# Scattering rows to expert regions inside the batch loop, and expert passes written out

## What was changed

Every batch now finds the places of its own rows: a product with a triangular table ranks them, running fill counts per expert are kept, and five indirect transfers write the rows into a region of DRAM per expert, one behind another. The region's beginning is padded with ones at setup, its end in the placing stage. The placing stage keeps only the tables, the padding and the last part of the output's load; most loads go into the last batch's block. The passes are written out in one block of 72 without a loop. The up product is done with the weights still (four products whose result is already turned), so that the turn back falls away; its bias moves into a maximum with minus c1 and into c2 (relu(x + c1) = max(x, -c1) + c1). ScalarE copies each pass's up weights to a fixed place. Eight tiles at a time are stored as they become final. The scheduler's estimate for one step ("more") goes from 4.0 to 2.0.

```diff
-XT_RING = 3
+XT_RING = 4
+STORE = 8
-        step(f, "all", 4.0, "more", after=[(DVE, "flag")], takes=[("more", 2)], ends=["more"])
+        step(f, "all", 2.0, "more", after=[(DVE, "flag")], takes=[("more", 2)], ends=["more"])
-        step(b, DVE, 1.4, "xs", after=[(DVE, "route", 1)])
         step(b, DVE, 0.4, "OH", after=[(DVE, "route", 1)])
-        step("out", SP, 0.3, "rows_out", after=[(DVE, "xs")], lag=3)
+        step(b, DVE, 0.8, "xs", after=[(DVE, "route", 1)])
+        step(b, PE, 0.4, "rank", after=[(DVE, "OH")], takes=[("rank", 1)])
+        step(b, DVE, 2.2, "places", after=[(PE, "rank")], ends=["rank"])
+        step(b, POOL, 6.8, "scatter", after=[(DVE, "places"), (DVE, "xs")], lag=3)
...
+                for e in range(E):
+                    sp.dma_start(x_bins[e * BIN:e * BIN + ROWS, :], ones[:]).then_inc(loaded, 16)
...
+                    def scatter():
+                        pool.wait_ge(place_ready, 1)
+                        pool.wait_ge(xs_ready, 1)
+                        for t in range(NT):
+                            w = TW if t < NT - 1 else LAST
+                            g.indirect_dma_start(out=x_bins, out_offset=bass.IndirectOffsetOnAxis(ap=place_u[0:w, t:t + 1], axis=0),
+                                                 in_=xn[0][0:w, t, 0:D], in_offset=None).then_inc(scattered, 16)
+                    if back:
+                        pool.wait_ge(scattered, by * (16 * NT) + 16 * NT)
...
+                    def rank():
+                        pe.wait_ge(oh_now, 1)
+                        wait_free(pe, "rank")
+                        now = OH[:].rearrange("p t e -> p (t e)")
+                        mm(P1("rank")[0:TW, 0:NT * E], before[:], now, start=True, stop=True)
+                        mm(P1("rank")[:, NT * E:2 * NT * E], ones[0:TW, :], now, start=True, stop=True).then_inc(FULL("rank"), 1)
...
+                    def places():
+                        link(V.tensor_copy(ahead[:, 0, :], fill[:]))
+                        for t in range(NT - 1):
+                            link(V.tensor_tensor(ahead[:, t + 1, :], ahead[:, t, :], many[:, t, :], ALU.add))
+                        link(V.tensor_tensor(fill[:], ahead[:, NT - 1, :], many[:, NT - 1, :], ALU.add))
+                        V.tensor_tensor(ahead[0:TW], ahead[0:TW], before_me, ALU.add).then_inc(READ("rank"), 1)
+                        wait_read(dve, "rank")
+                        link(V.tensor_tensor(ahead[0:TW], ahead[0:TW], OH[:], ALU.mult))
+                        link(V.tensor_reduce(place_f[:], ahead[0:TW], AX_X, ALU.add))
+                        V.tensor_copy(place_u[:], place_f[:]).then_inc(place_ready, 1)
...
-                for n in range(B * NT):
-                    w = TW if n % NT < NT - 1 else LAST
-                    g.indirect_dma_start(out=x_sorted, out_offset=bass.IndirectOffsetOnAxis(ap=pos_u[0:w, n:n + 1], axis=0),
-                                         in_=xall[0:w, n // NT, D * (n % NT):D * (n % NT) + D], in_offset=None).then_inc(scattered, 16)
...
+                for e in range(E):
+                    end = sp.value_load(end_tab[0:1, e:e + 1], min_val=0, max_val=E * BIN - ROWS)
+                    sp.dma_start(x_bins[bass.ds(end, ROWS), :], ones[:]).then_inc(pads_written, 16)
...
-        with nc.Fori(0, PASSES) as q:
+        with nc.Block() as passes:
...
+                    elif lo + 2 * STORE <= whole and i >= lo + STORE + E + XT_RING:
+                        sp.wait_ge(y_added, lo + STORE - 1 + E)
+                        sp.dma_start(rows_out[lo * ROWS:(lo + STORE) * ROWS, :].rearrange("(t p) d -> p t d", p=ROWS),
+                                     y_sum[:, lo:lo + STORE, :]).then_inc(out_stored, 16)
...
+                    for c in range(FC):
+                        last = mm(ps[0][:, i % 2, ROWS * c:ROWS * c + ROWS], w1_now[:, i % 2, 128 * c:128 * c + 128], xtT[:, i % 2, :],
+                                  start=True, stop=True)
-                    def turn_up(i):
...
+                        A(w1_now[:, i % 2, :], w1f[:, bass.ds(e * (FC * 128), FC * 128)], ACT.Copy).then_inc(w1_ready, 1)
...
-                            V.tensor_tensor(up_b[:, i % 2, :], ps[0][:, i % 2, :], c1f[:, bass.ds(e * (FC * 128), FC * 128)],
-                                            ALU.add).then_inc(up_ready, 1)
+                        V.tensor_tensor(upT[:, i % 2], ps[0][:, i % 2, :].rearrange("p (c n) -> p c n", c=FC),
+                                        minus_c1[:, bass.ds(e * FC, FC)].unsqueeze(2).broadcast_to([128, FC, ROWS]), ALU.max).then_inc(upT_ready, 1)
```

More of the change, by code:

```diff
@@ L353, in fusion_kernel @@
     PAIRED = SORTED + E - 1
[L354 to L356 removed]
+    PP = PAIRED
+    BIN = ROWS + B * N + ROWS
     def sb(name, shape, dt=F32):
@@ L439, in fusion_kernel @@
         ex = sb("ex", [128, T])
-        OH = sb("OH", [TW, B * NT, E])
+        OH = sb("OH", [TW, NT, E])
+        fill = sb("fill", [128, E])
+        bin_row = sb("bin_row", [128, E])
+        ahead = sb("ahead", [128, NT, E])
+        place_f = sb("place_f", [TW, NT])
+        place_u = sb("place_u", [TW, NT], U32)
+        c1T = sb("c1T", [128, E, FC])
+        minus_c1 = sb("minus_c1", [128, E * FC])
         tidx8 = sb("tidx8", [SW, 4, 8], U32)
@@ L488, in fusion_kernel @@
         xnT.append(cut(BACK + 4 * N * TH_RING, D, T))
[L490 to L495, removed]
+        c2_s, y_sum = cut(0, ROWS, E, D), cut(E * D, ROWS, SORTED, D)
+        at = E * D + SORTED * D
+        over, gt, part, own = [cut(at + E * a, 128, E, n) for a, n in ((0, SORTED), (SORTED, PP), (SORTED + PP, PP), (SORTED + 2 * PP, PP))]
+        w1_now = cut(at + E * (SORTED + 3 * PP), 128, 2, FC * 128)
         xt = xb[:, 0:XT_RING * D].rearrange("p (a c) -> p a c", a=XT_RING)
         xtT, y_row = [xb[:, (XT_RING + i) * D:(XT_RING + i + 2) * D].rearrange("p (a c) -> p a c", a=2) for i in (0, 2)]
[L498 to L505, removed]
+        upT = xb[:, (XT_RING + 4) * D:(XT_RING + 4 + 2 * FC) * D].rearrange("p (a c n) -> p a c n", a=2, c=FC)
+        tables = xb[:, (XT_RING + 4 + 2 * FC) * D:]
+        tile_no = tables[:, 0:SORTED]
+        pair_no, pair_e, pair_t, pair_lo, pair_hi, pair_at, mask, real = [tables[:, SORTED + PP * i:SORTED + PP * i + PP] for i in range(8)]
+        assert SORTED + 8 * PP <= RES * RES - (XT_RING + 4 + 2 * FC) * D
         total = sb("total", [128, E])
@@ L513, in fusion_kernel @@
         shift = sb("shift", [128, E])
-        over = cut(at + SORTED * D + B * NT * D, 128, E, SORTED)
+        turned_sum = sb("turned_sum", [128, E])
         row_no = sb("row_no", [128, 1])
[L516 to L522, removed]
+        e_tab = sb("e_tab", [1, PP], I32)
+        t_tab = sb("t_tab", [1, PP], I32)
+        at_tab = sb("at_tab", [1, PP], I32)
+        end_tab = sb("end_tab", [1, E], I32)
         ps = [ctx.enter_context(nc.psum_tensor(f"ps{i}", [128, 2, 512], F32)) for i in range(4)]
@@ L545, in fusion_kernel @@
         batch_sems = range(full[0].num, dve_link.num + 1)
-        now_ready = sem("now_ready")
+        scattered = sem("scattered")
         xt_in = [sem(f"xt_in{i}") for i in range(XT_RING)]
-        xt_full, xtT_ready = sem("xt_full"), sem("xtT_ready")
-        up_full, up_ready, upT_full, upT_ready = sem("up_full"), sem("up_ready"), sem("upT_full"), sem("upT_ready")
+        xt_full, xtT_ready, w1_ready = sem("xt_full"), sem("xtT_ready"), sem("w1_ready")
+        up_full, upT_ready = sem("up_full"), sem("upT_ready")
         y_full, y_read, y_added = sem("y_full"), sem("y_read"), sem("y_added")
-        pass_sems = range(now_ready.num, y_added.num + 1)
-        loaded, setup_done, zeroed, x0_in = sem("loaded"), sem("setup_done"), sem("zeroed"), sem("x0_in")
+        loaded, setup_done, zeroed, ones_made, x0_in = sem("loaded"), sem("setup_done"), sem("zeroed"), sem("ones_made"), sem("x0_in")
         vcT_full, tables_ready, box0_step = sem("vcT_full"), sem("tables_ready"), sem("box0_step")
-        place_full, place_step, pos_ready = sem("place_full"), sem("place_step"), sem("pos_ready")
-        xall_in, last_loaded, pads_zero, iotas = sem("xall_in"), sem("last_loaded"), sem("pads_zero"), sem("iotas")
-        scattered, tables_made, out_stored = sem("scattered"), sem("tables_made"), sem("out_stored")
+        place_step, ends_ready, c2_full = sem("place_step"), sem("ends_ready"), sem("c2_full")
+        last_loaded, pads_zero, pads_written, iotas = sem("last_loaded"), sem("pads_zero"), sem("pads_written"), sem("iotas")
+        tables_made, out_stored, weights_in = sem("tables_made"), sem("out_stored"), sem("weights_in")
+        rows_out = out.rearrange("b t d -> (b t) d")
+        whole = B * N // ROWS
+        rest = B * N - whole * ROWS
+        EARLY = (B - 1) * N // ROWS
         def box_sum(i, step):
@@ L605, in _ @@
                     sp.dma_start(w1b[32 * dj:32 * dj + K, :], tW1[D + dj:D + K * K:K, :]).then_inc(loaded, 16)
-                N_LOADS[0] = 16 * (len(loads) + K)
```

(183 more changed lines are left out.)

151 lines of the change are left out of this document (35 added, 116 removed).

## The computation

```python
h = h + _L1_attn_ref(_layernorm(h), ...)
xf = _layernorm(h).reshape(-1, d)
probs = jax.nn.softmax(xf @ Wg + bg, axis=-1)
pmax, routes = jnp.max(probs, axis=-1), jnp.argmax(probs, axis=-1)
xs = xf * pmax[:, None]
for e in range(E):
    hid = jax.nn.relu(xs @ W1[e] + b1[e])
    y = hid @ W2[e] + b2[e]
    out_tok = jnp.where((routes == e)[:, None], y, out_tok)
h = h + out_tok[jnp.argsort(routes)].reshape(b, s, d)
```

## The kernel as it stood

| what | us |
|---|---|
| median of three runs | 5711.81 |
| profiled execution, its own time | 5735.75 |
| span of the profiled execution | 5734.0 |
| TensorE busy | 5071.7 (88%) |
| ScalarE busy | 3824.9 (67%) |
| VectorE busy | 3159.0 (55%) |
| GpSimd busy | 1198.3 (21%) |
| end of the last batch's block, in the span | 5322 |
| TensorE busy in 5400 to 5450 us | 0.00 of 50 |
| TensorE busy in 5500 to 5550 us | 37.10 of 50, granted clock 0.86 |
| TensorE busy in 5600 to 5650 us | 47.13 of 50, granted clock 0.98 |

### Its profile

The page is one execution under the profiler, slowest core; times in us unless marked ns, Lnnn a source line. Parts: engine busy times, 40 slices in busy tenths (PEclk is TensorE's granted clock), DMA queues, the critical chain, the costliest instruction groups (busy, mean ns, idle before and its releaser), DMA issues. The chain is left out here.

```text
span 5734.0 us, 114280 instructions
## 1 busy us (share of the span) xinstructions
PE 5071.7 (88%) x44079; PEld 3099.1 (54%) x44079; DVE 3159.0 (55%) x9310; ACT 3824.9 (67%) x6225; POOL 1198.3 (21%) x989
## 2 busy tenths in 40 slices
PE   5798999999999999999999999999999999976076
PEld 2355565646565555656564656555565656552044
DVE  4556574757565665656475756566565647320233
ACT  1215868687785968686868778595858686868022
POOL 2212213040312131220304031213122030300500
PEclk8579999999999999999999999999999999987588
DMA  2000000000000000000000000000000000010401
GB/s 86 16 16 16 16 6 30 5 16 18 18 16 20 16 20 16 20 16 6 31 5 16 18 18 16 20 16 20 16 20 16 6 31 5 2 34 1 108 20 47
DMA packets 69876, 120.97 MB, mean 21 GB/s; under 512 B 10959, under 2 KB 55867, under 8 KB 62907
## 3 DMA queue, kind: packets, MB, share of 16 engines
q1 hardware_dynamic: 66235, 109.02, 5.8%
q0 software_dynamic: 3072, 4.27, 0.3%
HBM read 62.16 MB, written 17.01 MB: 14 GB/s over the span
## 5 line engine op out<-in xcount | busy, mean ns | idle before, releaser
L1260 ACT ACTIVATE arena<-K,Q 128x518 f32<-128x518 f32 x4160 | 2683.4, 719 | 334.8 <-PE ps L1142 212.2
L1142 PE MATMUL ps<-arena,wasel 128*32 128x259 f32 x16640 | 1162.0, 402 | 83.2 <-ACT arena L1260 76.6
L1436 DVE BATCH_NORM_STATS2 tally<-arena 104x6 f32<-104x259 f32 x2560 | 918.9, 417 | 492.4 <-ACT arena L1207 491.8
L1207 ACT ACTIVATE arena<-ps,ntau 104x518 f32<-104x518 f32 x1280 | 816.5, 690 | 463.0 <-PE ps L901 376.9
L811 POOL TENSOR_TENSOR arena<-arena 104x518 f32<-104x518 f32 x640 | 739.7, 1177 | 1343.8 <-DVE arena L1544 1342.1
L1142 PEld LDWEIGHTS ps<-arena,wasel 128*32 128x32 f32 x16640 | 468.4, 112 | 664.2 <-issue 244.8
L901 PE MATMUL ps<-arena 64*104 64x259 f32 x5120 | 752.7, 412 | 83.6 <-ACT arena L1207 49.2
L1544 DVE TENSOR_SCALAR arena<-ps 104x518 f32<-104x518 f32 x640 | 416.3, 692 | 537.4 <-PE ps L1046 533.6
L901 PEld LDWEIGHTS ps<-arena 64*104 64x104 f32 x5120 | 423.7, 172 | 381.1 <-issue 255.3
L796 POOL TENSOR_TENSOR rstd<-vare,neg_half 104x5 f32<-104x5 f32 x64 | 75.1, 1173 | 2456.8 <-DVE vare L1353 2456.8
L1118 PE MATMUL ps<-w,arena 128*104 128x128 f32 x5120 | 581.7, 273 | 0.0
(11 more groups left out here) (261 smaller groups left out, 4485.0 us busy)
## 6 DMA issues: line engine op xcount, KB each, us to landing
xb<-in_x SPq DMA_DIRECT2D x17, 2048.0 KB, 7.8
arena<-arena SPq DMA_DIRECT2D x32, 1040.0 KB, 5.8
xb<-x_sorted SPq DMA_DIRECT2D x72, 64.0 KB, 1.8
x_rows<-xn SPq DMA_DIRECT2D x16, 260.0 KB
arena<-x_rows SPq DMA_DIRECT2D x1, 4160.0 KB
w<-in_L_ffn_W SPq DMA_DIRECT2D x2, 2048.0 KB, 8.5
w<-in_L_ffn_W SPq DMA_DIRECT2D x16, 256.0 KB, 6.9
out<-arena SPq DMA_DIRECT2D x1, 4096.0 KB, 16.0
```

The costliest lines, as they stand in the source:

```text
L1142: last = mm(ps[LOGITS][32 * g:32 * g + 32, c, 0:HALF], wasel[:, m, :], th[:, n % TH_RING, N * g + HALF * c:N * g + HALF * c + HALF], start ...
L1207: A(halves(R[:, n % RING_R, :]), P(key)[0:TW, :, 0:HALF], ACT.Relu, bias=ntau[:, hd, t:t + 1]).then_inc(READ(key), 1)
L1260: made = A(th[:, n % TH_RING, N * g:N * g + N], K2[:, 0:N], ACT.Tanh, bias=Q2[:, i:i + 1])
L1436: last = V.bn_stats(tally[:, hh, t, c, :], R[:, slot, HALF * c:HALF * c + HALF])
```

## Forecast, written ahead of the run

It took the serial tail behind the last batch, and whether new per-batch work ends before its block, to set the time: 5712 - 108 - 44 - 13 + 16 + 15 + 4 = 5582, say 5580 us, range 5525 to 5625.

## Measured

Change in run time: -1.2%.

The changed kernel takes 5635.61 us, median of 4 runs (5631.45 to 5654.83), against 5707.28 us of the kernel before (5700.87 to 5711.87): a ratio of 0.9875 with a 95% interval of 0.9855 to 0.9894. It is faster by 72 us (1.25%), clear of the noise; 132 us (2.3%) were forecast, and the time lies outside the range of 5525 to 5625 us.

The account below looks back on a forecast made before the run.

Parts of the forecast that it names:

- the term for the loop: Batch loop: 18.7 us between row store and next block hold about 12 us of new work; about 1 us an iteration, +15.
- The sentence on the range: Range 5525 to 5625 us: the loop's altered instruction order, in either direction, was said to be most of its width.
- The strongest way to a slower kernel: Loop: scatters and places delay GpSimd's squares or the block's end by 20 us an iteration, +280, about 5845 us; slower 0.03.
- The placing stage: After the last batch: 80 serial scatters of about 105 us go, the 138 us stage keeps an estimated 30 us: -108.
- The passes: 72 passes 2.75 us apart, limited by VectorE and register loads; 213 us with one start for some 257 with four: -44.
- The final store: End of the kernel: issuing the store takes 12.64 us; all but the last tiles now go earlier: -13.
- The last two blocks: Last two batches: rank product, places and five scatters stand behind each, +8 us each, 16 together.
- The setup: Setup at the kernel's start: added loads cost +4 us.

## Afterwards

### Why the prediction was wrong

**What happened.** The stages behind the last batch got 173 us shorter, close to the 165 us forecast. The batch loop took most of the missing gain: 60 us more over its 14 iterations, where 15 us were forecast.

**The main cause of the missing gain is the instruction order of the batch loop.** The change adds steps to the list from which a scheduler orders each block, and the loop came out in another order. An iteration then takes 314.9 us in place of 310.6 us. With all the new work kept and the loop put back into the old order the kernel took 5577.76 us, and an iteration 311.0 us. The kernel before in the new order, with none of the new work, took 5784.49 us against 5720.25 us of the kernel before beside it, and an iteration 315.2 us. So the order, with the plan of the PSUM banks that the scheduler makes along with it, costs 4 to 5 us an iteration, and the work about 0.4 us.

**The step that failed** was the term for the loop. It said that 18.7 us remain between the row store and the next block, enough for about 12 us of rank product, places and scatters, so that "only about 1 us an iteration shows, +15". It held the old order fixed and put the new steps into its gap. For the old order the price is about right: with all the new work in it an iteration took 0.4 us more than before. But the order was not fixed, and the term measured 60 us. The sentence on the range did name the altered order as the main uncertainty, and gave it no price. With 60 us in place of 15 us the same sum, 5582 us, comes to 5627 us, just above the range of 5525 to 5625 us; the median, 5635.61 us, lies 9 us above that. With every term as the two traces have it the sum is 5616 us, and the last 20 us stay open: the traced run of before took 24 us more than the 5712 us from which the sum starts, 19 of them in the second batch's block.

The price could have been had before any run. The function that orders a block also returns the time at which the block ends by its estimates. Worked out from the two kernels, that is 312.2 us for the loop's block of before and 315.1 us for that of the changed kernel, or 317.1 us with the estimate of the step "more" (all engines read a flag) left at 4.0: 4.9 us more, where 4.3 us were measured. With the rank, places and scatter steps taken out of the list again it still ends at 315.8 us; that the scaled rows then stand behind the one-hot table, with a shorter estimate and no row store behind them, is enough for another order.

**The strongest way to a slower kernel** was to be GpSimd's squares held up by the scatters, 20 us an iteration. That didn't happen: with the scatters and without them an iteration in the new order took 314.9 and 315.2 us.

**The placing stage** was to lose 108 us and lost 122.9 us (147.3 to 24.4 us). The mechanism was right: the 80 scatters were its serial part. Of the 15 us that were missing, 9 lie in the end of the stage, which had been put at some 5460 us while the first pass began at 5469.3 us, and 6 in what is left of it, 24.4 us and not 30.

**The passes** were to gain 44 us, by restarts that fall away, with VectorE and its register loads as the limit of the steady state. They gained 37.0 us. The 257 us that had been taken for the four rounds fit a first pass at some 5460 us; they were 248.1 us, so 9 us of the forecast gain belonged to the placing stage, and the passes of the changed kernel took 211.1 us in place of 213. These 9 us cancel in the tail's sum, which is closer than either term. Late passes still start 2.74 us apart on VectorE although TensorE's turn is gone. The kernel before with one round in place of four had its passes in 208.6 us, a little less than the changed kernel's 211.1 us: the restarts alone make up the whole gain, and the still weights, with the copies and stores that came with them, brought none. TensorE had been busy for 47.2 of 50 us in the middle of that one round (5530 to 5580 us) and was busy for 37.8 of 50 us in the changed kernel (5500 to 5550 us), both at a granted clock of 1.00, and the passes came no closer together.

The Trainium skill bears on the restarts: its page "Runtime: NRT & Kernel Launch", section "Instruction fetch mechanics", says that a taken branch to code outside the window that is loaded has to wait for that code. The rows show 39.5 us for three restarts, 13.2 us each, with 4.56 us of issue ahead of a round's first copy; they don't tell the branch's share from that of the barrier, of the pipeline's refill and of the clock, which was granted at 0.86 to 0.98 in the four rounds and at 1.00 in the middle of the one.

**The final store** was to gain 13 us and gained 13.0 us (16.6 to 3.6 us). **The last two blocks** were to grow by 16 us and grew by 12.8 us (243.6 to 251.5 and 197.7 to 202.5 us), their own new order included. **The setup** was to grow by 4 us; the first text load came at 49.35 in place of 45.62 us.

**What stays open** is at which point the new order loses its 4.3 us. Most of it is idle time of TensorE: 18.3 us an iteration in place of 14.9, 18.8 us in the new order without the work, 14.8 us in the old order with it. But this is a sum of gains and losses. The end of an iteration has a check of the entmax evaluations, a flag made from it that all engines read, and then the thresholds (taus) that TensorE turns. In the new order the check stands 13.5 us ahead of the next block and not 26.5 us, and TensorE waits 3.7 us for the flag ahead of the taus, where it had waited 0.1 us; its wait ahead of the turns of the normed rows fell from 2.6 to 0.4 us; the others rose by some 2 us in small parts. When two value projections were put into the wait for the flag, it fell to 1.99 us, and the iteration still took 315.4 us: TensorE lost 1.4 us in the middle of the block where the projections had been, and its idle time was 17.7 us. A single wait can't be named for it. The scheduler's lowered estimate for the step "more" is not the cause: with the old estimate the kernel took 5627.58 us and an iteration 314.6 us.

### What to carry to other kernels

Where an order is worked out from a list of steps, a new step is priced by the order that comes out, not by the gap that the old order had for it: compare the orders of all engines and the ends that the scheduler gives for them, and put the new work into the old order by hand as a second candidate. In a tail of small serial stages, count by the stage and by the restart; that sum came out within 8 of 173 us here. When an operation is taken off an engine that is busy for 47 of 50 us, look first whether another engine's chain of operations and register loads has the same period, as VectorE's 2.75 us had.

### What the runs showed that I had not expected

The same work in another order moved the loop by 1.5% (310.6 to 315.2 us), while the added work, with 6.5 us of scatters on GpSimd, moved it by 0.1%. And a wait that stands open in the trace is not always time to be had: cutting it from 3.67 to 1.99 us gave nothing back.

The early blocks differ between runs of the same order, along with the clock: with the same instructions the second batch's block took 304.9 us at a granted clock of 0.82 in its window and 286.1 us at 0.89. In the five other traces it took 292.1 us at 0.85, 289.4 to 295.3 us at 0.86 and 283.5 us at 0.89. I had taken the difference between the first two traces for an effect of the change.
